# Attention and a tree FFN on one core: attending in quarters of the array, in two banks by turns

**Profiler page.** The page is one execution under the profiler, slowest core; times in us unless marked ns, Lnnn a source line. Parts: engine busy times, 40 slices in busy tenths (PEclk is TensorE's granted clock), DMA queues, the critical chain, the costliest instruction groups (busy, mean ns, idle before and its releaser), DMA issues.

```text
span 1007.0 us, 35421 instructions
## 1 busy us (share of the span) xinstructions
PE 986.9 (98%) x11030; PEld 843.4 (84%) x11030; DVE 732.6 (73%) x3149; ACT 876.7 (87%) x3049; POOL 624.1 (62%) x909
## 2 busy tenths in 40 slices
PE   5899999999999999999999999999999999999998
PEld 4688888888888888888888888888888888888886
DVE  4777777777777777767777777877777777777764
ACT  4889889889888989888998898998888888899895
POOL 1666566656666656666666666665666565666563
PEclk9999999999999999999999999999999999999999
DMA  4000000000000000000000000000000000000000
GB/s 136 7 8 12 12 8 8 8 11 11 9 8 6 11 11 12 6 11 6 11 11 11 7 11 6 11 11 12 6 9 8 11 11 11 7 6 11 7 7 12
DMA packets 23505, 12.49 MB, mean 12 GB/s; under 512 B 4592, under 2 KB 22768, under 8 KB 23408
## 3 DMA queue, kind: packets, MB, share of 16 engines
q1 hardware_dynamic: 23408, 11.55, 4.8%
HBM read 7.35 MB, written 4.19 MB: 11 GB/s over the span
## 4 chain that ended last, share of the span: by engine, by line
PE 96%; ACT 1%; DMA 1%; DVE 1%; issue 1%; SPq 1%; DVEq 0%; ACTq 0%
PE ps_o L367 19%; PE ps_s L335 16%; PE ps_s L322 16%; PE ps_w L385 9%; PE ps_t L281 8%; PE ps_t L283 6%; PE ps_t L282 6%; PE ps_x L281 4%; PE ps_x L283 4%; PE ps_x L282 4%; PE ps_w L421 2%; PE ps_x L411 1%; PE ps_w L393 1%; DMA bv_b<-in_bv 1%; PE ps_x L429 1%
## 5 line engine op out<-in xcount | busy, mean ns | idle before, releaser
L798 POOL TENSOR_TENSOR p_sb<-p_sb,inv 128x256 f32<-128x256 f32 (+1 forms) x512 | 413.6, 829 | 295.3 <-DVE inv L527 295.3
L691 ACT ACTIVATE p_sb<-p_sb,low 128x128 f32<-128x128 f32 (+1 forms) x1024 | 457.2, 453 | 66.7 <-DVE low L536 66.2
L536 DVE CUSTOM_DVE_ANT_0 p_sb<-ps_s,mask 128x128 f32<-128x128 f32 (+1 forms) x1024 | 301.9, 351 | 131.8 <-PE ps_s L322 126.8
L691 ACT ACTIVATION_READ_ACCUMULATOR p_sb<-p_sb,low 128x1 f32 x1024 | 201.2, 196 | 0.0
L367 PE MATMUL ps_o<-pt_sb,v_sb 128*64 128x256 f32 (+1 forms) x2048 | 194.7, 332 | 0.2 <-DVE pt_sb L522 0.2
L367 PEld LDWEIGHTS ps_o<-pt_sb,v_sb 128*64 128x64 f32 x2048 | 126.8, 136 | 75.4 <-issue 37.9
L335 PE MATMUL ps_s<-ident,p_sb 128*128 128x128 f32 x1536 | 188.9, 273 | 0.2 <-DVE low L536 0.2
L322 PE MATMUL ps_s<-qk 64*64 64x128 f32 (+3 forms) x4096 | 171.7, 304 | 1.1 <-ACT qk L703 1.0
L335 PEld LDWEIGHTS ps_s<-ident,p_sb 128*128 128x128 f32 x1536 | 170.8, 140 | 0.9 <-issue 0.7
L281 PE MATMUL ps_t<-xt_hi,wqk_hi 128*128 128x256 f32 x512 | 158.7, 310 | 5.3 <-ACT qk L703 5.3
L283 PE MATMUL ps_t<-xt_hi,wqk_lo 128*128 128x256 f32 x512 | 144.9, 283 | 0.0
(11 more groups left out here) (85 smaller groups left out, 1383.4 us busy)
## 6 DMA issues: line engine op xcount, KB each, us to landing
xin<-in_x SPq DMA_DIRECT2D x64, 64.0 KB, 2.3
out<-res SPq DMA_DIRECT2D x64, 64.0 KB, 2.1
wqt<-in_wq_t SPq DMA_DIRECT2D x2, 256.0 KB, 3.3
wkt<-in_wk_t SPq DMA_DIRECT2D x2, 256.0 KB, 4.6
wv_f<-in_wv SPq DMA_DIRECT2D x1, 512.0 KB, 6.7
bv_b<-in_bv SPq DMA_DIRECT2D x1, 512.0 KB, 8.2
wo_f<-in_wo SPq DMA_DIRECT2D x1, 512.0 KB, 4.0
lvt<-in_leaf_values_t SPq DMA_DIRECT2D x1, 128.0 KB, 2.8
```

The costliest lines, as they stand in the source:

```text
L536: last = V.tensor_tensor_reduce(p_sb[p % PBUF][:, h, lo:hi], ps_s[p % 2][h][:, lo:hi], mask[:, lo:hi], 1.0, MASKED, ALU.add, ALU.min, low[ ...
L691: last = A.activation(p_sb[p % PBUF][:, h, lo:hi], p_sb[p % PBUF][:, h, lo:hi], ACT.Exp, bias=low[p % LBUF][:, h, t:t + 1], scale=-1.0, ac ...
L798: last = G.tensor_tensor(s[:, :, lo:hi], s[:, :, lo:hi], r[:, :, t:t + 1].to_broadcast([P, 2, hi - lo]), ALU.mult)
```

**Old kernel.**

- time, median of 3 (lowest to highest): 1007.82 us (1007.49 to 1008.42)
- profiled execution: time, span: 1008.84 us, 1007.0 us
- granted TensorE clock: 0.996
- busy: TensorE / ScalarE / VectorE / GpSimd: 98% / 87% / 73% / 62%
- chain that ended last, TensorE's share: 96%
- its largest lines: L367 attending 19%, L335 transposing 16%, L322 scores 16%
- TensorE idle before L367 / L322, all calls: 0.2 / 1.1 us

**Reference program.**

```python
xn = _layernorm(x)
Q, K, V = (einsum(W_h, xn) + b_h for each)          # 16 heads of 64
QK = einsum('bqhd,bkhd->bhqk', Q, K)                # causal: -inf above the diagonal
soft = softmax(QK_masked / sqrt(64), axis=-1)
attn = einsum('bhqk,bkhd->bqhd', soft, V)
attention = einsum('em,bqe->bqm', W_O, attn.reshape(..., 1024)) + b_O
gate = sigmoid((xn @ Wq.T) @ routers.T)             # a binary tree of depth 8
ffn = (_leaf_probs(gate) @ leaf_values) @ Wout_w.T + Wout_b
return x + attention + ffn
```

**Patch.**

- `attend` is made in quarters of the array: 64 rows of keys by 64 columns of a head. Of each tile of keys, a half is multiplied only with the queries that see any of it. It is called twice in a slot; a bank belongs to each pair (`ps_o` to the first, `ps_t` to the second), and each call gives one half of the rows to one pair and the other half to the other.
- The first call now stands behind the scores of the slot's first pair, the second behind those of its second pair.
- `ps_t` is shared with the projections: the first call waits for `qk_kept` of the slot's second pair, and a projection waits for `at_split`. The first projection of a slot moves behind values and transposed probabilities, the second to the end of the slot.
- The rounding of the attended values is shared: ScalarE rounds the second pair's, VectorE the first's; VectorE splits both, in two operations in place of one.
- The orders of ScalarE and VectorE within a slot change, as the diff shows.

```diff
+        ps_at = (ps_o, ps_t)
...
             def project(p, turn):
...
                 wait(pe, qk_kept, p, turn, PLOOP)
+                wait(pe, at_split, 2 * min(p // 2 - V_LAG, SLOTS), turn, 2 * LOOP)
...
-            def attend(q, turn):
+            SEEN_BY = (((0, 0, HALF), (0, P, 2 * P), (1, P, 2 * P)), ((0, 0, 2 * P), (1, 3 * HALF, 2 * P)))
+
+            def attend(q, half, turn):
                 b, n = q // QUADS, 2 * (q % QUADS)
-                if n == 0:
-                    wait(pe, v_kept, VQ * (b + 1), turn, 2 * VQ)
-                if q == 0:
-                    pe.wait_ge(lw_kept, 1)
-                for h in range(2):
-                    wait(pe, pt_kept[h], 2 * q + 2, turn, PLOOP)
-
-                wait(pe, at_split, q, turn, LOOP)
-                for j in range(2):
-                    for k, (lo, hi, c) in enumerate(((0, 2 * P, 0), (2 * P, 3 * P, P))):
+                if half == 0:
+                    if n == 0:
+                        wait(pe, v_kept, VQ * (b + 1), turn, 2 * VQ)
+                    for h in range(2):
+                        wait(pe, pt_kept[h], 2 * q + 2, turn, PLOOP)
+
+                    wait(pe, at_split, 2 * q, turn, 2 * LOOP)
+                    wait(pe, qk_kept, min(2 * (q + V_LAG) + 2, 2 * SLOTS), turn, PLOOP)
+                else:
+
+                    wait(pe, half_attended, 4 * (q + 1), turn, 4 * LOOP)
+                pe.sem_inc(attending_begun, 1)
+
+                for i in range(3):
+                    for r in (1, 0):
+                        if i == len(SEEN_BY[r]):
+                            continue
+                        j = r ^ half
+                        k, lo, hi = SEEN_BY[r][i]
+                        keys = slice(r * HALF, (r + 1) * HALF)
                         for h in range(2):
                             col = (2 * (n + j) + h) * DH
-                            last = nc.tensor.matmul(ps_o[h * DH:(h + 1) * DH, j * SEQ + c:(j + 1) * SEQ],
-                                                    v_sb[b % 2][:, k, col:col + DH],
-                                                    pt_sb[(2 * q + j) % TBUF][:, h, lo:hi],
-                                                    start=(j == 0 and k == 0), stop=(k == 1),
+                            last = nc.tensor.matmul(ps_at[j][h * DH:(h + 1) * DH, lo:hi],
+                                                    v_sb[b % 2][keys, k, col:col + DH],
+                                                    pt_sb[(2 * q + j) % TBUF][keys, h, k * P + lo:k * P + hi],
+                                                    start=(half == 0 and i == 0),
+                                                    stop=(half == 1 and i == len(SEEN_BY[r]) - 1),
                                                     skip_group_check=True)
-                last.then_inc(pv_done, 1)
+                            if i == len(SEEN_BY[r]) - 1:
+                                last.then_inc(pv_done if half else half_attended, 1)
...
             def slot(q, turn):                                   # TensorE
                 if is_quad(q):
                     scores(2 * q, turn)
+                if is_quad(q - V_LAG):
+                    attend(q - V_LAG, 0, turn)
+                if is_quad(q):
                     scores(2 * q + 1, turn)
                 if is_quad(q - V_LAG):
-                    attend(q - V_LAG, turn)
+                    attend(q - V_LAG, 1, turn)
                 if n == 0 and is_row(b - 2):
                     transpose_out(b - 2, turn)
-                if is_quad(q + 1):
-                    project(2 * q + 2, turn)
-                if is_quad(q - T_LAG):
-                    transpose_probabilities(2 * (q - T_LAG), turn)
-                    transpose_probabilities(2 * (q - T_LAG) + 1, turn)
...
                 if n == 3 and 0 < b + 1 < BATCH:
                     values(b + 1, 0, turn)
+                if is_quad(q - T_LAG):
+                    transpose_probabilities(2 * (q - T_LAG), turn)
+                    transpose_probabilities(2 * (q - T_LAG) + 1, turn)
                 if is_quad(q + 1):
-                    project(2 * q + 3, turn)
+                    project(2 * q + 2, turn)
...
                 if n == 2 and is_row(b + 1):
                     transpose_x(b + 1, turn)
+                if is_quad(q + 1):
+                    project(2 * q + 3, turn)
...
-            def split_attended(q, turn):
-                i = q % 2
-                wait(dve, at_rounded, q + 1, turn, LOOP)
+            def round_attended(q, turn):                         # VectorE
+                wait(dve, pv_done, 4 * (q + 1), turn, 4 * LOOP)
                 wait(dve, wo_done, q - 1, turn, LOOP)
-                V.tensor_tensor(at_lo[i][:].rearrange("p j q -> p (j q)"), ps_o[:],
-                                at_hi[i][:].bitcast(f32).rearrange("p j q -> p (j q)"), ALU.subtract)\
-                    .then_inc(at_split, 1)
+                V.tensor_copy(at_hi[q % 2][:, 0, :], ps_at[0][:, 0:SEQ]).then_inc(at_rounded[0], 1)
+
+            def split_attended(q, j, turn):
+                wait(dve, at_rounded[j], q + 1, turn, LOOP)
+                wait(dve, wo_done, q - 1, turn, LOOP)
+                V.tensor_tensor(at_lo[q % 2][:, j, :], ps_at[j][:, 0:SEQ], at_hi[q % 2][:, j, :].bitcast(f32),
+                                ALU.subtract).then_inc(at_split, 1)
...
             def slot(q, turn):                                   # VectorE
                 if is_quad(q):
+                    mask_scores(2 * q, turn)
                     mask_scores(2 * q + 1, turn)
                 if n == 0 and is_row(b - 2):
                     finish(b - 2, turn)
                 if is_quad(q - V_LAG):
-                    split_attended(q - V_LAG, turn)
-                if is_quad(q - T_LAG):
-                    keep_transposed(2 * (q - T_LAG), turn)
-                    keep_transposed(2 * (q - T_LAG) + 1, turn)
-                if is_quad(q):
-                    invert_totals(2 * q, turn)
+                    split_attended(q - V_LAG, 1, turn)
+                    round_attended(q - V_LAG, turn)
+                    split_attended(q - V_LAG, 0, turn)
...
                     keep_values(b + 1, 0, turn)
+                if is_quad(q - T_LAG):
+                    keep_transposed(2 * (q - T_LAG), turn)
+                    keep_transposed(2 * (q - T_LAG) + 1, turn)
+                if is_quad(q):
+                    invert_totals(2 * q, turn)
...
             def round_attended(q, turn):                         # ScalarE
-                A.activation(at_hi[q % 2][:].rearrange("p j q -> p (j q)"), ps_o[:], ACT.Copy)\
-                    .then_inc(at_rounded, 1)
+                A.activation(at_hi[q % 2][:, 1, :], ps_at[1][:, 0:SEQ], ACT.Copy).then_inc(at_rounded[1], 1)
...
             def slot(q, turn):                                   # ScalarE
-                if is_quad(q - 1):
-                    exponentials(2 * q - 1, 1, turn)
                 if is_quad(q):
                     exponentials(2 * q, 0, turn)
                 if is_quad(q - V_LAG):
                     round_attended(q - V_LAG, turn)
                 if is_quad(q):
                     exponentials(2 * q, 1, turn)
-                if is_quad(q + 1):
-                    keep_projected(2 * q + 2, turn)
+                    exponentials(2 * q + 1, 0, turn)
                 if is_quad(q - T_LAG):
                     keep_transposed(2 * (q - T_LAG), turn)
                     keep_transposed(2 * (q - T_LAG) + 1, turn)
+                if is_quad(q + 1):
+                    keep_projected(2 * q + 2, turn)
                 if is_quad(q):
-                    exponentials(2 * q + 1, 0, turn)
+                    exponentials(2 * q + 1, 1, turn)
+                if n == 3 and is_row(b - 1):
+                    keep_sum(b - 1, turn)
                 if is_quad(q + 1):
                     keep_projected(2 * q + 3, turn)
```

More of the change, by code:

```diff
@@ L193, in attention_and_tree_ffn @@
         pt_kept = [sem("pt_kept0"), sem("pt_kept1")]
+        attending_begun = sem("attending_begun")
+        half_attended = sem("half_attended")
         pv_done = sem("pv_done")
-        at_rounded = sem("at_rounded")
+        at_rounded = [sem("at_rounded0"), sem("at_rounded1")]
         at_split = sem("at_split")
@@ L299, in make_lw @@
                 pe.wait_ge(loaded_leaves, 2 * 16)
+                pe.wait_ge(rw_split, 1)
                 for c in range(LC):
-                    last = nc.tensor.matmul(ps_o[:, c * DM:(c + 1) * DM], lvt[:, c * P:(c + 1) * P], wot[:],
+                    last = nc.tensor.matmul(ps_w[:, c * DM:(c + 1) * DM], lvt[:, c * P:(c + 1) * P], wot[:],
                                             start=True, stop=True)
@@ L371, in attend @@
                                                     skip_group_check=True)
-                last.then_inc(pv_done, 1)
+                            if i == len(SEEN_BY[r]) - 1:
```

(38 more changed lines are left out.)

**Predicted.** TensorE, busy 98% of the span, was taken to bound the kernel. A 0.52 us stall less 0.13 us saved made about 0.39 us a slot, 50 us in all: 1058 us, range 1022 to 1085.

**After the run.** Slower: a run takes 16.0% more time than it did.

The changed kernel takes 1168.68 us (median of 4 runs, 1167.58 to 1170.28) against 1007.88 us: a ratio of 1.160, 95% interval 1.158 to 1.162. It is 160.8 us slower, 1.26 us for each of the 128 slots.

A forecast was written before the change was run, and what follows sets the result against it.

The forecast's parts named there:

- the right direction: Whole kernel: slower by over 0.2%, chance 0.86; within 0.2%, 0.03; faster by over 0.2%, 0.11.
- Attending will wait until the second projection is copied out: Before attending: ScalarE's 1.12 us copy covered only by one pair's scores, 0.63 us; TensorE stands about 0.5 us every slot.
- Quarters will save 0.13 us a slot: Attending: 640 column steps in place of 768, but 40 instructions in place of 16; 1.45 us down to 1.32.
- the excess over the column count: Attending in quarters, judged by scores: 640 steps take 1.26 us in 32 instructions; so 1.25 to 1.5 us, put at 1.32.
- a net 0.39 us: Each slot: 0.52 us stall against 0.13 us saved, about 0.39 us longer, 50 us in all.
- the sum itself: Whole slot: 0.52 us stall, 0.13 saved, about 0.39 us a slot, 50 us in all, giving 1058 us.
- ScalarE's order: ScalarE within a slot: its own order may add some time; no size given, left in the range.
- ScalarE cannot shorten the wait: Copy before attending: ScalarE has one microsecond idle in a slot and now waits longer for the attended values.
- The strongest way to the other side: Wait hidden as scores behind a projection start late, and quarters reach column count: 0.2 us a slot less, 982 us; faster 0.11.
- Its other half: Attending: quarters reach their column count, part of the case for 0.2 us a slot less, 982 us.

**Why the prediction was wrong.**

The main cause of the 160.8 us is the waiting round the PSUM bank that the attended values and the projections now share: TensorE stands in two gaps of every slot, before attending until ScalarE has copied the projection out, and before the next projection until VectorE has split the attended values, of both banks where only one had to be free. Beside it TensorE stops at each jump back of the longer loop. Three edits put one upon the other show the sizes: with the loop written out the time fell by 45.9 us, with the projection waiting only for the values in its own bank by a further 54.3 us, and with half of the second pair's copy left out (that kernel computes something else) by a further 46.5 us, to 1022.1 us, 1.4% above the kernel before. The other 14 us are not explained by a run.

The prediction was 1058 us, range 1022 to 1085: the right direction, and a third of the loss. With the loop written out and the projection waiting for its own bank alone, the kernel took 1068.6 us, inside that range. The 100 us between that and the measured time are two costs that the prediction's sum did not have. Point by point:

- Attending will wait until the second projection is copied out, some 0.52 us a slot: right in mechanism, somewhat small. The copy ended 1.03 us after TensorE had turned to the scores (593.14 to 594.17), where 1.12 had been forecast, and only one pair's scores cover it. In the trace with the loop written out the block of scores and attending takes 3.02 us; where the projection was moved ahead, so that hardly anything was waited for there, it takes 2.36. The wait is 0.66 us, 84 us in all.
- Quarters will save 0.13 us a slot: right in sign, too small. 2.36 us against 2.71 before are 0.35 us, 45 us in all. I had taken the excess over the column count from the scores and carried it to attending. The trace with halves in the new order gives what I left out: going between quarters and halves has a price of its own, 0.31 us a slot for two more alternations, though all matmuls are the same. One pair's scores took 0.71 us there between halves, and 0.60 us where attending between them was in quarters too, so it is not the cutting into two rounds that costs. So this pair of terms, forecast as a net 0.39 us, came to 0.31 us, 40 us. That the net came so near is in part luck: the wait was 0.14 us longer than forecast and the saving 0.22 us larger, and the two errors took each other off.
- The step that failed is the sum itself, 0.52 us of waiting less 0.13 saved: it holds the wait before attending as the bank's only new wait and leaves the rest to the range, as ScalarE's order. It has no term for the next projection's wait, which cost 54.3 us, and none for the longer loop body, which cost 45.9. I followed the shared bank through one of its gaps and not round the whole slot. The gap from attending to the next projection needs ScalarE's rounding and VectorE's split, behind four masking operations for each pair, and has only the values and the transposes, 2.0 us, to cover it. The 54.3 us are measured by a wait that ends two VectorE operations, 0.78 us, sooner.
- What is left of the time. The order of the engines left another gap shorter too, between the two projections: transposes and values lay in it before, and now the output projection and one short piece of other work. It cost hardly anything: TensorE's waits there are 5.3 us in all with the loop written out, and were 5.3 us before. What stands beside the gaps is open in part. With the loop written out and the wait for the own bank alone the span is 59.5 us longer than before; summed over the timelines, some 43 us of it lie in the block of scores and attending, none between the transposes and the next projection, and some 17 us in all the rest: about 23 more in the steps of the projections, 6 less elsewhere. Half of the 23 is that a projection is now followed by scores in quarters, 0.21 us after its last matmul begins (592.93 to 593.14), where the output projection had followed after 0.12.
- Not in the prediction at all: the length of the loop's body. TensorE has 28% more matmul instructions, and it stood 2.95 us before the first scores of each of 13 turns, 38.4 us in all, with the granted clock at 0.50 behind ten of the stops. Written out, the same code took 45.9 us less. With 20 matmuls in a call put back to 8 (as instructions of two passes: 24 fewer in a slot), and order, bank and loop unchanged, not one such stop was left, and the time was 23.3 us less than the change's. The Trainium skill, "Runtime: NRT & Kernel Launch", section "Instruction fetch mechanics", says that TensorE holds 2048 instructions, refilled in blocks of 16 KiB with 256 instructions each, and that a taken branch must fetch before it goes on if its target is not in the current window of two such pages. The traces agree with the fetching and the size of a block: fetches of 16.4 KB, 17 on that queue before and 139 after. They do not agree with the window of two pages, 512 instructions: matmuls and weight loads alone are about 1,380 a turn before, and that loop jumped back with no stop. With 1,760 a turn after it stopped; where between them the limit lies no run here shows, since waits and register instructions come on top, uncounted.
- ScalarE cannot shorten the wait: not what counted. Its busy share fell to 74%; what counted was when its copies and roundings came. That the copy's length sets the wait is shown by leaving half of it out, 46.5 us.
- The strongest way to the other side, that the wait is hidden behind scores that start late, did not happen: the scores began 0.21 us after the last projecting matmul and attending 1.17 us after them. Its other half did: quarters came nearer to their column count, with 0.35 us saved.

Why both banks are needed at all: the Trainium skill, "TensorEngine Tiling (Array Packing)", section "Gotcha 1: PSUM Pressure", says that different row tiles cannot use one PSUM bank at the same time. No run here shows it. Quarters with a bank that is not shared at all weren't tried either, since the kernel leaves none of the eight free, so what such a kernel would take is open.

My first theory in the experiments fell too: that the bank's cycle has a fixed length, so that moving the second projection would change nothing. With that projection ahead of the output projection the kernel took 1225.9 us, 57.2 us more, with the wait for the copy moved from attending (45.3 to 10.8 us) to the second projection (4.9 to 111.9 us).

**What to carry to other kernels.**

When a buffer gets a second user, write down all its uses in the order of one period, and for each pair of neighbours two numbers: how long the emptying of the buffer takes, with the queue of the engine that does it, and how much work of the waiting engine lies between. Sum what is uncovered; do not stop at the first gap found. When several values must be ready before a buffer is free, wait for those that lie in it and no more. And when more instructions are put into a loop, look in the profile for idle time before the first instruction of each turn that nothing on record explains, and at the count of instruction packets (139 against 17 here; packets alone do not mean stops, since the written-out code had 116 and none). Here the stops ate 45.9 us, as much as the 45 us that the finer tiles brought.

**What the runs showed of the hardware.**

- A jump back over a loop body that had grown by 24 matmuls and as many weight loads in each of 8 slots stopped TensorE for 2.7 to 3.5 us, and behind ten of the 13 stops its granted clock was 0.50 (1.2 GHz) for at least 2 us; behind the other three it was 1.00. The same code in a straight line had no stop.
- Alternating between matmuls on quarters and on halves of the array costs time: the same scores in quarters and attending in halves took 2.71 us a slot as two rounds and 3.02 us as four. All in quarters, with attending a sixth shorter in columns, they took 2.36 us, which is 1.84 ns for each of 1,280 column steps against 1.92 and 2.14 ns for each of 1,408.
- A wait costs TensorE more than its idle time in the profile. Taking away the wait for the split gave back 54.3 us, where the table of waits had shown 22.3 us: TensorE's busy time fell with it, from 1016.0 to 989.1 us with the same matmuls. The row of the transposes lasts 1.47 us, and unwaited the projection begins 1.23 us after its start, so up to 0.24 us a time counted as busy while nothing followed.
